# Two PSUM-to-SBUF copies change engines: head 5 goes from ScalarE to VectorE, head 6 from VectorE to ScalarE

**Profile.** The page is one execution under the profiler, slowest core; times in us unless marked ns, Lnnn a source line. Parts: engine busy times, 40 slices in busy tenths (PEclk is TensorE's granted clock), DMA queues, the critical chain, the costliest instruction groups (busy, mean ns, idle before and its releaser), DMA issues.

```text
span 1327.1 us, 42751 instructions
## 1 busy us (share of the span) xinstructions
PE 1286.9 (97%) x13008; PEld 1105.6 (83%) x13008; DVE 1046.4 (79%) x3847; ACT 1059.9 (80%) x3187; POOL 824.6 (62%) x1162
## 2 busy tenths in 40 slices
PE   7999989999999999999899999899999999999996
PEld 6888888888888888888689888788888888888885
DVE  5788867887878787878678998578788878787886
ACT  3444459989898999899768787689998898889985
POOL 3455645777777777777523333467777777777775
PEclk9999999999999999999999999999999999999999
DMA  5233310110100011000022222100011001100100
GB/s 151 97 115 117 103 73 24 40 37 32 40 36 35 32 40 39 32 32 34 33 97 103 103 101 89 49 34 34 34 40 40 32 32 40 40 32 32 40 26 33
DMA packets 50749, 71.90 MB, mean 54 GB/s; under 512 B 6000, under 2 KB 26096, under 8 KB 50672
## 3 DMA queue, kind: packets, MB, share of 16 engines
q1 hardware_dynamic: 50672, 70.93, 15.0%
HBM read 12.20 MB, written 8.39 MB: 16 GB/s over the span
## 4 chain that ended last, share of the span: by engine, by line
PE 83%; DVE 8%; issue 4%; ACT 2%; POOL 1%; DMA 1%; DVEq 1%; SPq 0%; POOLq 0%; ACTq 0%
PE ps L245 38%; PE ps L783 19%; PE ps L800 9%; PE ps L763 9%; PE ps L413 3%; PE ps L819 2%; PE ps L1166 2%; DVE stats L444 1%; DVE probs L1248 1%; DVE probs_t L1259 1%; DVE probs_t L1305 1%; ACT probs L918 1%; DMA x_in<-x_res 1%; DMA x_res<-in_L_gnn_Wo 0%; DVE mean_var L452 0%
## 5 line engine op out<-in xcount | busy, mean ns | idle before, releaser
L918 ACT ACTIVATE probs<-probs,neg_max 128x256 f32<-128x256 f32 x1024 | 510.2, 502 | 48.1 <-DVE neg_max L998 45.2
L998 DVE CUSTOM_DVE_ANT_0 probs<-ps,mask 128x256 f32<-128x256 f32 x1024 | 385.1, 419 | 156.8 <-PE ps L763 155.6
L783 PE MATMUL ps<-ident,probs 128*128 128x128 f32 x2048 | 322.4, 280 | 9.3 <-ACT probs L918 4.9
L783 PEld LDWEIGHTS ps<-ident,probs 128*128 128x128 f32 x2048 | 224.3, 140 | 82.0 <-DVE probs_t L1008 36.2
L459 POOL TENSOR_SCALAR var_eps<-mean_var 128x2 f32<-128x2 f32 x128 | 24.7, 193 | 277.0 <-DVE mean_var L452 277.0
L918 ACT ACTIVATION_READ_ACCUMULATOR probs<-probs,neg_max 128x1 f32 x1024 | 195.5, 191 | 0.0
L1008 DVE COPY probs_t<-ps 128x512 f32<-128x512 f32 x256 | 176.4, 689 | 23.1 <-PE ps L783 22.8
L928 ACT ACTIVATE probs_t<-ps 128x512 f32<-128x512 f32 x256 | 150.8, 589 | 35.1 <-PE ps L783 35.1
L471 POOL TENSOR_SCALAR y_out<-y_sb,mean_var,rstd 128x256 f32<-128x256 f32 x124 | 151.8, 1228 | 0.5 <-POOL rstd L463 0.5
L800 PE MATMUL ps<-probs_t,v_sb 128*32 128x256 f32 x2048 | 137.0, 385 | 1.3 <-ACT probs_t L928 1.3
L675 POOL TENSOR_SCALAR recip_rep<-recip,defined 128x256 f32<-128x256 f32 x128 | 59.7, 477 | 110.9 <-DVE recip L1013 110.9
(11 more groups left out here) (193 smaller groups left out, 3833.0 us busy)
## 6 DMA issues: line engine op xcount, KB each, us to landing
x_res<-y_out SPq DMA_DIRECT2D x96, 256.0 KB, 2.3
x_in<-x_res SPq DMA_DIRECT2D x96, 256.0 KB, 2.3
x_in<-in_x SPq DMA_DIRECT2D x32, 256.0 KB, 2.8
out_y<-y_out SPq DMA_DIRECT2D x32, 256.0 KB, 2.1
x_res<-in_L_gnn_W SPq DMA_DIRECT2D x3, 256.0 KB, 4.6
x_res<-in_L_gnn_Wq SPq DMA_DIRECT2D x2, 256.0 KB, 4.7
x_res<-in_L_gnn_Wk SPq DMA_DIRECT2D x2, 256.0 KB, 5.0
x_res<-in_L_gnn_Wv SPq DMA_DIRECT2D x2, 256.0 KB, 5.2
```

What stands on the lines that cost most here:

```text
L783: last = nc.tensor.transpose(ps[:, bank, kt * N + qt * P:kt * N + (qt + 1) * P], probs[:, h, qt, kt * P:(kt + 1) * P], ident[:])
L918: last = nc.scalar.activation(probs[:, h, qt, :], probs[:, h, qt, :], ACT.Exp, bias=neg_max[:, g.par, j:j + 1], scale=-1.0, accum_out=sums ...
L998: last = nc.vector.tensor_tensor_reduce(probs[:, h, qt, :], ps[:, BANK_S + h % HG, qt * N:(qt + 1) * N], mask[:, qt, :], -SCALE, HIGHEST, ...
```

**Starting point.**

| | before |
|---|---|
| median of 3 runs | 1330.05 us |
| the profiled execution's own time | 1329.33 us |
| its span in the profile | 1327.1 us |
| PE busy | 1286.9 us (97%) |
| PE weight load busy | 1105.6 us (83%) |
| DVE busy | 1046.4 us (79%) |
| ACT busy | 1059.9 us (80%) |
| POOL busy | 824.6 us (62%) |
| copies by DVE (L1008) | 256 of 689 ns |
| copies by ACT (L928) | 256 of 589 ns |
| exponentials on ACT (L918) | 1024 of 502 ns, and as many sum reads of 191 ns |
| share of PE in the chain that ended last | 83% |

**Computes.**

```python
q = split_heads(h @ Wq.T + bq)      # k, v likewise; 8 heads of 32
scores = jnp.einsum('bhqd,bhkd->bhqk', q, k) * scale
scores = jnp.where(mask, -jnp.inf, scores)
attn = jax.nn.softmax(scores, axis=-1)
out = jnp.einsum('bhqk,bhkd->bhqd', attn, v)
return out.transpose(0, 2, 1, 3).reshape(b, n, D_MODEL) @ Wo.T + bo
...
x = _layernorm(x + _L1_gnn_ref(...), axis=-1)
```

**Change tried.** DVE copies heads 0, 2, 4, 5 and ACT heads 1, 3, 6, 7. The semaphores count copies by engine, and each wait now names the head that it waits for. In the lists of work, DVE's copy of head 6, which stood behind the maximum of the next graph's head 0 and ahead of `xt_l`, is gone, and the copy of head 5 stands ahead of that maximum; ACT's copy of head 5, which stood ahead of `xt_h`, is gone, and the copy of head 6 stands behind the exponentials of head 7.

```diff
+DVE_COPIES, ACT_COPIES = (0, 2, 4, 5), (1, 3, 6, 7)
...
+                def copied(g, h):
+
+                    if h in DVE_COPIES:
+                        return self.s["copied_by_dve"], g.count(H // 2, DVE_COPIES.index(h) + 1)
+                    return self.s["copied_by_act"], g.count(H // 2, ACT_COPIES.index(h) + 1)
...
                 def transpose_probs(g, h):
                     pe.wait_ge(S["exp_ready"], g.count(H, h + 1))
...
+                    elif h:
+                        pe.wait_ge(*self.copied(g, h - 1))
                     else:
-                        wait(pe, S["pt_odd"], g.count(H // 2, h // 2))
+                        wait(pe, *self.copied(g + -1, H - 1))
...
# ACT's step
                         exps(g, 6)
-                        pt_odd(g, 5)
                     if g.has(2):
                         self.act_xt_high(act, g + 2, S["v_ps"])
                     if now:
                         exps(g, 7)
+                        act_copy(g, 6)
...
# DVE's step
-                        pt_even(g, 4)
+                        dve_copy(g, 4)
                         masked_max(g, 7)
+                        dve_copy(g, 5)
                     if after and not g.is_number(-1):
                         masked_max(g + 1, 0)
-                    if now:
-                        pt_even(g, 6)
                     if g.has(2):
                         self.dve_xt_low(dve, g + 2)
```

More of the change, by code:

```diff
@@ L635, in __init__ @@
                                      "pt_ps",
-                                     "pt_even", "pt_odd",
+                                     "copied_by_dve", "copied_by_act",
                                      "pv_done",
@@ L645, in __init__ @@
                 self.probs_bank = probs_bank
+                def copied(g, h):
+                    if h in DVE_COPIES:
+                        return self.s["copied_by_dve"], g.count(H // 2, DVE_COPIES.index(h) + 1)
+                    return self.s["copied_by_act"], g.count(H // 2, ACT_COPIES.index(h) + 1)
+                self.copied = copied
                 def all_used_before(eng, h):
@@ L770, in transpose_probs @@
                     bank = self.probs_bank(g, h)
[L771 to L778, removed]
+                    if bank == BANK_X and h == 3:
+                        pe.wait_ge(S["recip_t_ready"], g.count())
+                        pe.wait_ge(*self.copied(g, 2))
+                    elif g.is_number(B - 1) and h > 3:
+                        pe.wait_ge(*self.copied(g, h - 2))
+                    elif h:
+                        pe.wait_ge(*self.copied(g, h - 1))
                     else:
-                        wait(pe, S["pt_odd"], g.count(H // 2, h // 2))
+                        wait(pe, *self.copied(g + -1, H - 1))
                     for kt in range(NT):
@@ L794, in pv @@
                         pe.wait_ge(layers[2].s["max_ready"], B)
-                    pe.wait_ge(S["pt_even"], g.count(H // 2, 2 * ot + 2))
-                    pe.wait_ge(S["pt_odd"], g.count(H // 2, 2 * ot + 2))
+                    pe.wait_ge(*self.copied(g, DVE_COPIES[2 * ot + 1]))
+                    pe.wait_ge(*self.copied(g, ACT_COPIES[2 * ot + 1]))
                     for kt in range(NT):
@@ L809, in transpose_recip @@
                     if g.is_number(B - 1):
-                        pe.wait_ge(S["pt_odd"], g.count(H // 2, H // 2))
+                        pe.wait_ge(*self.copied(g, 7))
                         if self.L == 1:
@@ L921, in exps, with act_copy @@
                     last.then_inc(S["exp_ready"], 1)
-                def pt_odd(g, h):
+                def act_copy(g, h):
                     act.wait_ge(S["pt_ps"], g.count(H, h + 1))
@@ L928, in pt_odd @@
                     nc.scalar.activation(probs_t[:, h, :], ps[:, self.probs_bank(g, h), :], ACT.Copy
-                                         ).then_inc(S["pt_odd"], 1)
+                                         ).then_inc(S["copied_by_act"], 1)
                 def recip_t_copy(g):
@@ L946, in step @@
                     if before and not g.is_number(B):
-                        pt_odd(g + -1, 7)
+                        act_copy(g + -1, 7)
                     if now:
@@ L953, in step @@
                         exps(g, 2)
-                        pt_odd(g, 1)
+                        act_copy(g, 1)
                     if before:
@@ L962, in step @@
                     if now:
-                        pt_odd(g, 3)
+                        act_copy(g, 3)
                         exps(g, 5)
@@ L973, in step @@
                         exps(g, 7)
+                        act_copy(g, 6)
                     if g.is_number(B - 1):
-                        pt_odd(g, 7)
+                        act_copy(g, 7)
                 return step
@@ L1001, in masked_max, with dve_copy @@
                     last.then_inc(S["max_ready"], 1)
-                def pt_even(g, h):
+                def dve_copy(g, h):
                     dve.wait_ge(S["pt_ps"], g.count(H, h + 1))
@@ L1007, in pt_even @@
                         self.all_used_before(dve, h)
-                    nc.vector.tensor_copy(probs_t[:, h, :], ps[:, BANK_PT, :]).then_inc(S["pt_even"], 1)
+                    nc.vector.tensor_copy(probs_t[:, h, :], ps[:, self.probs_bank(g, h), :]).then_inc(S["copied_by_dve"], 1)
                 def recip_sums(g):
@@ L1055, in step @@
                         masked_max(g, 2)
-                        pt_even(g, 0)
+                        dve_copy(g, 0)
                         masked_max(g, 3)
@@ L1063, in step @@
                         masked_max(g, 4)
-                        pt_even(g, 2)
+                        dve_copy(g, 2)
                     if before:
@@ L1137, in wh @@
                         pe.wait_ge(layers[1].s["y_summed"], B)
-                        pe.wait_ge(layers[1].s["pt_even"], H // 2 * B)
-                        pe.wait_ge(layers[1].s["pt_odd"], H // 2 * B)
+                        pe.wait_ge(layers[1].s["copied_by_dve"], H // 2 * B)
+                        pe.wait_ge(layers[1].s["copied_by_act"], H // 2 * B)
                     wait(pe, S["wh_ready"], g.count())
@@ L1347, in opening @@
                     eng.wait_ge(before.s["recip_t_ready"], B - 1)
-                    eng.wait_ge(before.s["pt_odd"], H // 2 * B)
+                    eng.wait_ge(before.s["copied_by_act"], H // 2 * B)
                 for name in {0: ["mi_scaled"], 1: ["v_ready"], 2: ["wh_ready", "e_src_ready"]}[L - 1]:
```

**Estimate beforehand.** The prediction took TensorE to bound the kernel in the attention layers; 60 steps at 0.15 us give 9 us, at a mean of 0.19 us 11 us, lowered to 8 us, so 1322 us, range 1317.5 to 1326.5.

**Effect.** Change in run time: -0.91%.

The changed kernel takes 1317.4 us (median; 1317.26 to 1320.17) against 1329.94 us of the kernel before in the same comparison: a ratio of 0.9909, 95% interval 0.9891 to 0.9926, so faster by 12.5 us by the medians. The span of the profiled execution went from 1327.1 to 1315.0 us.

A forecast was written before the change was run, and what follows sets the result against it.

The forecast's parts named there:

- q waits for `xt_l`: Opening attention-layer steps: q's excess of 0.15 and 0.23 us is put down to `xt_l`, which can end about 0.6 us sooner.
- head 5's copy costs nothing on VectorE: On VectorE: the moved copy falls into the 1.77 us in which that engine waits for scores.
- ScalarE's copy of head 6 does not hold the transpose of head 7 longer: Behind head 7's exponentials: a 0.59 us copy would end by 465.98 us, against 465.96 on VectorE.
- The sum: Two attention layers, 60 steps: 9 us at 0.15 us, 11 at a mean of 0.19, lowered to 8 us.
- the larger excess of every second step: At q: may be the loop's turn on TensorE's sequencer, left unchanged; without those steps 5 to 6 us remain.

**Why the prediction was mostly right, and which step of it failed.**

The main cause of the gain: head 6's copy on VectorE held TensorE ahead of q, the projection that opens a step, in each of 60 steps of the two attention layers, and it no longer stands there. In 58 of them that is worth 0.19 us a step on average, 11.0 us; in the first step of each layer, where TensorE has no output projection to run while it waits for the copy, 0.6 us each. The copy held q in two ways. `xt_l`, the low half of q's input, stood behind that copy on VectorE. And the transpose of head 7, the last work on TensorE ahead of q, waited for that copy. Layers 1 and 3, from first to last q, went from 907.8 to 895.4 us, which is, to within rounding, all of the 12.5 us. With head 6's copy alone moved to ScalarE these layers took 896.6 us; with head 5's copy alone moved to VectorE, 907.5 us.

Point by point:

- That q waits for `xt_l`, and that the change takes the wait away: right. `xt_l` ended 0.11 us ahead of q's first weight load before and 0.54 us ahead of it after, and q groups of 1.58 to 1.67 us became 1.44 us. In the changed kernel, with nothing but `xt_l` put behind one more masked maximum on VectorE, the q groups were 1.67 us again and the time 1335.7 us. It was not all of what held q, though: with half of `xt_l` left out and no copy moved, 7.1 of these layers' 12.4 us came.
- That head 5's copy costs nothing on VectorE: right. It fell into VectorE's gap, and with that move alone the kernel took 1330.6 us, against 1330.4.
- That ScalarE's copy of head 6 does not hold the transpose of head 7 longer: right, and the bound was far too careful. It was put at no later than VectorE's, 0.12 us ahead of the transpose; it came 0.51 us ahead of it, 0.43 to 0.44 us at the loop's jumps back. About 0.2 us of that is head 5's copy gone from ScalarE: with head 6's copy alone moved, it came 0.23 to 0.32 us ahead.
- The sum: this is the step that failed. The full sum of 60 steps at a mean of 0.19 us, 11 us, is what the steady steps gained (58 of 0.19 us); the 0.6 us more in each layer's first step was not in it. The sum was then cut to 8 us because the larger excess of every second step "may be the turn of the loop on TensorE's own sequencer, which the change leaves as it is". The loop is as it was, but its turns cost q nothing after the change. In the kernel before, the larger excess stood in the 22 steps (11 a layer) that end a turn, and the last of each layer leaves the loop without a jump. Head 6's copy and `xt_l` ended about 0.07 us later in all of them, and q followed `xt_l` by 0.12 to 0.17 us there, by 0.11 to 0.12 in the others; so the larger excess was for the most part `xt_l` coming later still. Hence 1322 us was forecast and 1317.4 measured, 0.1 us below the low end of the range.

What the turns do was shown with two kernels in which no copy changed engines. With `xt_l` computed for half of its columns, and so ending sooner, the kernel took 1323.2 us; the q groups at the loop's jumps back stayed at about 1.65 us, ten a layer, though `xt_l` had ended 0.39 us ahead of q. With head 6's copy halved in its place, `xt_l` ended no sooner than that in relation to the transpose, but the transpose of head 7 was released sooner; the long groups at the turns went, and the kernel took 1318.8 us. With the first of these two kernels unrolled further, so that each layer made five jumps back fewer, five long groups a layer went with them, 0.22 us each. So a jump back delays q where the transpose just ahead of it in TensorE's list is released only 0.11 us before it starts, and not where that release comes 0.26 us (head 6's copy alone moved), 0.31 us (halved copy) or 0.44 us (the change) before. The late release alone is not it either: where the loop is left without a jump, with half an `xt_l`, the release came 0.11 us before as well, and q started 0.39 us behind the transpose's first weight load, against 0.60 us at the jumps and 0.43 us after the change; that step was 0.04 us longer than the loop's other steps, those with a jump 0.25 us or more. The reading is that TensorE comes to the loop's branch only behind the release of that transpose, so a late release puts the jump into the open. The branch itself has no row in these traces, so this reading is argued from the starts around it.

The Trainium skill says on its page "Advanced Engine Details and Errata", in the section "Control Flow Timing", that a compare-and-branch takes about 108 ns and an unconditional one about 51 ns. By the Trainium skill's 108 ns the ten jumps saved by unrolling would give about 1.1 us, an estimate; 2.2 us were measured, which holds all that a jump costs and not the branch alone, and the measurement decides. No run here shows a branch by itself. On the Trainium skill's page "Perfetto Trace Analysis", in the section "Identifying Dependency Chains", it is said that an instruction that waits on several engines may have further wait instructions put ahead of it; the transpose of head 7 waits for exponentials and a copy, and no row here shows such instructions.

Two remainders. Halving the copy left 896.7 - 895.4 = 1.3 us of the layers' gain: the first graph's copy was left whole there, and the first step of each layer stayed 0.6 us longer. Moving head 6 alone left 1.2 us, 1.0 of it in layer 1, where TensorE waited 0.05 to 0.07 us longer for VectorE's copy of head 0 in ten steps and 0.29 us longer in one. Why it did so in layer 1 and not in layer 3 stays open.

**What to carry to other kernels.**

Where an engine that sets the time has no gaps of note, compare equal groups of its work with each other: a projection of 1.59 us among projections of 1.44 us showed the wait that the lists of waits hardly named. Then look at what stands ahead of the releasing instruction on its own engine; moving one 0.69 us copy off that place, alone, was worth 11.2 us in these layers, and 12.4 us with a second copy exchanged for it, which left the engines' loads as they were. A release that comes just in time is not free in a loop: in this kernel, where it stood directly ahead of the jump back, the jump showed behind it. So an excess at the turns is not to be taken as a fixed cost before the release ahead of it has been made early.

**What the runs showed of the hardware that was not expected.**

A jump back of TensorE's loop cost nothing to see when the last wait ahead of it had been met 0.26 us or more before its transpose started, and 0.22 us when it had been met only 0.11 us before; part of that time stands as "issue" in the profile. The same late release without a jump, at the way out of the loop, cost 0.04 us. In the steps that end a turn ScalarE's copy of head 6 and VectorE's `xt_l` also ended 0.07 to 0.08 us later against TensorE's work than in the other steps (0.44 instead of 0.51 us ahead of the transpose and 0.47 instead of 0.55 us ahead of q, in the kernel after).

From the end of the releasing VectorE instruction to the start of the weight load that waited for it, where that load waited for nothing else, most steps showed 0.11 to 0.12 us. The figure is not fixed: at some turns of the loop of the kernel before it was 0.17 us from `xt_l` to q (451.82 to 451.99), and with head 5's copy alone moved it was 0.05 us from head 6's copy to the transpose at the jumps (422.77 to 422.82).
